# First attention of a two-layer decoder: projections and gate in three f16 products, with parts of the loop reordered

### What does this kernel compute?

```python
h = rms_norm(x, norm1_w)
qkv = h @ w_qkv
q, k, v = jnp.split(qkv, 3, axis=-1)
q, k, v = (to_heads(q), to_heads(k), to_heads(v))
q = rms_norm(q, q_scale)
k = rms_norm(k, k_scale)
q, k = apply_rope(q, k, S, Dh)
gamma = jax.nn.sigmoid(jax.nn.silu(h @ gg_w1) @ gg_w2)
...
w_m = w_m * decay[None, None] * gamma[:, None, None, :, 0]
q_mem = jnp.einsum('bhqk,bhkd->bhqd', w_m, k)
...
attn = jnp.einsum('bhqd,bhkd->bhqk', q, k) * scale
attn = jnp.where(swa_masked[None, None], -jnp.inf, attn)
attn = jax.nn.softmax(attn, axis=-1)
attn_out = jnp.einsum('bhqk,bhkd->bhqd', attn, v)
```

### Which lines change?

`h` and the folded weights are each held as a rounded f16 value and the f16 remainder, the weights times `W_SCALE` (256). A product is the sum of three f16 products, and the scale is taken out where ScalarE reads the result. ScalarE rounds h and the weights, VectorE subtracts to get the remainders. On VectorE the rotary stands ahead of the division of the mixed values, and the normalisation of the next tile, one tile further ahead, stands before the squares. On TensorE and ScalarE the turned keys and queries and the masked keys come before the turned mix.

```diff
                 def gate_hidden(t):
-                    pe.wait_ge(hT_in, t + 1)
+                    pe.wait_ge(h_split, t + 1)
...
-                    for c in range(C):
-                        i = nc.tensor.matmul(gq_ps[0:GG, 0:P], gg1[:, c, :], hT[:, t % 2, c, :], start=c == 0, stop=c == C - 1)
+                    for n, (w, x) in enumerate(((g_high, h_high), (g_low, h_high), (g_high, h_low))):
+                        for c in range(C):
+                            i = nc.tensor.matmul(gq_ps[0:GG, 0:P], w[:, c, :], x[:, t % 2, c, :], start=n == 0 and c == 0, stop=n == 2 and c == C - 1)
...
-                    for c in range(C):
-                        nc.tensor.matmul(score_ps[:, 0, :], hT[:, t % 2, c, :], wqkv[:, c, 0:2 * D], start=c == 0, stop=c == C - 1)
+                    terms = ((h_high, w_high), (h_high, w_low), (h_low, w_high))
+                    for n, (x, w) in enumerate(terms):
+                        for c in range(C):
+                            nc.tensor.matmul(score_ps[:, 0, :], x[:, t % 2, c, :], w[:, c, 0:2 * D], start=n == 0 and c == 0, stop=n == 2 and c == C - 1)
                     for b in range(2):
-                        for c in range(C):
-                            for par in range(2):
...
+                        for n, (x, w) in enumerate(terms):
+                            for c in range(C):
+                                for par in range(2):
...
                 def turn_k(t):
                     pe.wait_ge(roped, t + 1)
+                    pe.wait_ge(h_split, min(t + 2, NT))
...
-                    if k >= 0:
-                        turn_mix(k)
                     if 0 <= k + 2 < NT:
                         turn_k(k + 2)
                         turn_q(k + 2)
                         gate_keys(k + 2)
+                    if k >= 0:
+                        turn_mix(k)
...
+                act.wait_ge(folded, 1)
+                act.activation(w_high[:, :, :], wqkv[:, :, :], ACT.Copy)
+                act.activation(g_high[:, :, :], gg1[:, :, :], ACT.Copy).then_inc(w_highs, 1)
...
+                    if 0 <= k + 2 < NT:
+                        bring_k(k + 2)
+                        bring_q(k + 2)
                     if k >= 0:
                         bring_mix(k)
                     if 0 <= k + 2 < NT:
-                        bring_k(k + 2)
-                        bring_q(k + 2)
                         bring_gated(k + 2)
...
+                dve.wait_ge(w_highs, 1)
+                dve.tensor_tensor(w_low[:, :, :], wqkv[:, :, :], w_high[:, :, :], ALU.subtract)
+                dve.tensor_tensor(g_low[:, :, :], gg1[:, :, :], g_high[:, :, :], ALU.subtract).then_inc(folded, 1)
...
+                def split_h(t):
+                    dve.wait_ge(hT_in, t + 1)
+                    dve.tensor_tensor(h_low[:, t % 2, :, :], hk_ps[:, 0:C * P].rearrange("p (c t) -> p c t", c=C), h_high[:, t % 2, :, :], ALU.subtract).then_inc(h_split, 1)
...
+                norm_x(0)
                 for k in range(-4, NT):
-                    if k + 4 < NT:
-                        norm_x(k + 4)
+                    if 0 <= k + 3 < NT:
+                        split_h(k + 3)
                     if 0 <= k + 1 < NT:
                         shift(k + 1)
                     if 0 <= k + 3 < NT:
                         gate_product(k + 3)
-                    if k == -2:
-                        squares(1)
+                    if 0 <= k + 2 < NT:
+                        rotary(k + 2)
                     if k >= 0:
                         norm(k)
                     if 0 <= k + 2 < NT:
                         scale_eye(k + 2)
-                        rotary(k + 2)
-                    if 0 <= k + 3 < NT and k != -2:
+                    if k + 5 < NT:
+                        norm_x(k + 5)
+                    if 0 <= k + 3 < NT:
                         squares(k + 3)
```

More of the change, by code:

```diff
@@ L384, in layer0_attention @@
         h = sc.sb("h", [P, 2, D])
-        hT = sc.sb("hT", [P, 2, C, P])
+        h_high = sc.sb("h_high", [P, 2, C, P], F16)
+        h_low = sc.sb("h_low", [P, 2, C, P], F16)
+        w_high = sc.sb("w_high", [P, C, 3 * D], F16)
+        w_low = sc.sb("w_low", [P, C, 3 * D], F16)
+        g_high = sc.sb("g_high", [P, C, GG], F16)
+        g_low = sc.sb("g_low", [P, C, GG], F16)
         gate_t = sc.sb("gate_t", [GG, 2, P])
@@ L416, in layer0_attention @@
         folded = s("folded")
-        hTs, hT_in = s("hTs"), s("hT_in")
+        hTs, hT_in, h_split = s("hTs"), s("hT_in"), s("h_split")
+        w_highs = s("w_highs")
         gate1, gate_tanh, gate_silu, gate2, gammas = s("gate1"), s("gate_tanh"), s("gate_silu"), s("gate2"), s("gammas")
@@ L482, in _ @@
                 feed_w.pad(pool)
-                pool.wait_ge(folded, 1)
+                pool.wait_ge(folded, 2)
                 for t in range(NT):
@@ L495, in _ @@
                 pe.sem_inc(mixed, 2)
-                pe.wait_ge(folded, 1)
+                pe.wait_ge(folded, 2)
                 def turn_h(t):
@@ L522, in make_qkv @@
                         pe.wait_ge(shifted, t)
-                    for c in range(C):
-                        nc.tensor.matmul(score_ps[:, 0, :], hT[:, t % 2, c, :], wqkv[:, c, 0:2 * D], start=c == 0, stop=c == C - 1)
+                    terms = ((h_high, w_high), (h_high, w_low), (h_low, w_high))
+                    for n, (x, w) in enumerate(terms):
+                        for c in range(C):
+                            nc.tensor.matmul(score_ps[:, 0, :], x[:, t % 2, c, :], w[:, c, 0:2 * D], start=n == 0 and c == 0, stop=n == 2 and c == C - 1)
                     for b in range(2):
-                        for c in range(C):
-                            for par in range(2):
-                                heads = wqkv[:, c, 2 * D:3 * D].rearrange("p (h r d) -> p r h d", r=2, d=HD)[:, par, :, :]
-                                i = nc.tensor.matmul(score_ps[par * S:(par + 1) * S, 1, b * P:(b + 1) * P].rearrange("p (h d) -> p h d", d=HD),
-                                                     hT[:, t % 2, c, b * S:(b + 1) * S], heads, start=c == 0, stop=c == C - 1, skip_group_check=True)
+                        for n, (x, w) in enumerate(terms):
+                            for c in range(C):
+                                for par in range(2):
+                                    heads = w[:, c, 2 * D:3 * D].rearrange("p (h r d) -> p r h d", r=2, d=HD)[:, par, :, :]
+                                    i = nc.tensor.matmul(score_ps[par * S:(par + 1) * S, 1, b * P:(b + 1) * P].rearrange("p (h d) -> p h d", d=HD),
+                                                         x[:, t % 2, c, b * S:(b + 1) * S], heads, start=n == 0 and c == 0, stop=n == 2 and c == C - 1,
+                                                         skip_group_check=True)
                     i.then_inc(qkvs, 1)
@@ L653, in bring_h @@
                         act.wait_ge(qkvs, t - 1)
-                    act.activation(hT[:, t % 2, :, :], hk_ps[:, 0:C * P].rearrange("p (c t) -> p c t", c=C), ACT.Copy).then_inc(hT_in, 1)
+                    act.activation(h_high[:, t % 2, :, :], hk_ps[:, 0:C * P].rearrange("p (c t) -> p c t", c=C), ACT.Copy).then_inc(hT_in, 1)
                 def gate_curve(t):
                     act.wait_ge(gate1, t + 1)
-                    act.activation(gate_t[:, t % 2, :], gq_ps[0:GG, 0:P], ACT.Tanh, scale=0.5).then_inc(gate_tanh, 1)
+                    act.activation(gate_t[:, t % 2, :], gq_ps[0:GG, 0:P], ACT.Tanh, scale=0.5 / W_SCALE).then_inc(gate_tanh, 1)
                 def gate_end(t):
@@ L663, in gate_end @@
                         act.wait_ge(eyes, t - 1)
-                    act.activation(gam[:, t % 2, 0:1], gq_ps[:, P:P + 1], ACT.Tanh, scale=0.25).then_inc(gammas, 1)
+                    act.activation(gam[:, t % 2, 0:1], gq_ps[:, P:P + 1], ACT.Tanh, scale=0.25 / W_SCALE).then_inc(gammas, 1)
                 def bring_qkv(t):
@@ L672, in bring_qkv @@
                         act.wait_ge(mixed, t)
-                    act.activation(qk[:, t % 2, :], score_ps[:, 0, :], ACT.Copy)
+                    act.activation(qk[:, t % 2, :], score_ps[:, 0, :], ACT.Copy, scale=1 / W_SCALE)
                     for par in range(2):
                         half = slice(par * S, (par + 1) * S)
-                        i = act.activation(vk[half, t % VR, :, :, par, 0:HD], score_ps[half, 1, 0:D].rearrange("p (b h d) -> p b h d", b=2, d=HD), ACT.Copy)
+                        i = act.activation(vk[half, t % VR, :, :, par, 0:HD], score_ps[half, 1, 0:D].rearrange("p (b h d) -> p b h d", b=2, d=HD),
+                                           ACT.Copy, scale=1 / W_SCALE)
                     i.then_inc(qkv_in, 1)
@@ L746, in _ @@
                 for c in range(C):
-                    dve.tensor_scalar(wqkv[:, c, :], wqkv[:, c, :], n1[:, c:c + 1], None, ALU.mult)
-                    dve.tensor_scalar(gg1[:, c, :], gg1[:, c, :], n1[:, c:c + 1], None, ALU.mult)
```

(9 more changed lines are left out.)

### What did one profiled run look like?

How to read it: one execution, slowest core, us unless ns; L and a number is a source line. 1 busy time by engine, 2 the same in 40 slices (tenths; PEclk the granted TensorE clock), 3 DMA queues, 4 the chain that set the end, 5 groups by cost and what they waited for, 6 DMA issues and landing times. The chain is left out here.

```text
span 1426.2 us, 27861 instructions
## 1 busy us (share of the span) xinstructions
PE 1178.2 (83%) x10719; PEld 774.2 (54%) x10758; DVE 893.3 (63%) x1699; ACT 571.7 (40%) x1014; POOL 443.8 (31%) x423
## 2 busy tenths in 40 slices
PE   2688884779889689977999999999968979985664
PEld 1455553436556467754666666666635557762332
DVE  3466654354253257654756867856558879976886
ACT  1455554343342267642332433332212346653222
POOL 3655551233331200001223232322336631112332
PEclk9899997889999889987999999999989989995778
DMA  7100000000000203216122121222100000000000
GB/s 246 22 2 2 1 2 1 0 1 1 1 1 1 64 23 83 68 39 205 60 69 65 62 76 60 67 69 73 47 0 0 0 2 3 3 2 0 16 15 30
DMA packets 53984, 52.88 MB, mean 37 GB/s; under 512 B 27550, under 2 KB 39656, under 8 KB 53864
## 3 DMA queue, kind: packets, MB, share of 16 engines
q1 hardware_dynamic: 52728, 51.20, 11.7%
q10 hardware_dynamic: 1136, 0.03, 0.0%
HBM read 48.86 MB, written 2.36 MB: 36 GB/s over the span
## 5 line engine op out<-in xcount | busy, mean ns | idle before, releaser
L1667 POOL TENSOR_TENSOR moe_h_low<-moe_hid,moe_h_high 128x512 f16<-128x512 f32 x96 | 112.0, 1166 | 285.9 <-ACT moe_h_high L1791 285.9
L1786 ACT ACTIVATE moe_sg<-moe_slot_ps 128x512 f32<-128x512 f32 x96 | 57.2, 596 | 222.4 <-PE moe_slot_ps L1693 215.1
L1693 PE MATMUL moe_slot_ps<-moe_z_high,w_high 128*128 128x512 f16 x384 | 115.6, 383 | 0.0
L1693 PE MATMUL moe_slot_ps<-moe_z_high,w_low 128*128 128x512 f16 x384 | 115.1, 382 | 0.0
L1693 PE MATMUL moe_slot_ps<-moe_z_low,w_high 128*128 128x512 f16 x384 | 114.8, 381 | 0.0
L1863 DVE SCALAR_TENSOR_TENSOR moe_tmp<-moe_slot_ps,moe_sg 128x512 f32<-128x512 f32 x96 | 66.1, 688 | 75.4 <-PE moe_slot_ps L1693 72.9
L1701 PE MATMUL moe_out_ps<-w_high,moe_h_high 128*128 128x256 f16 (+1 forms) x384 | 105.2, 274 | 7.1 <-POOL moe_h_low L1667 7.1
L1701 PE MATMUL moe_out_ps<-w_low,moe_h_high 128*128 128x256 f16 (+1 forms) x384 | 105.3, 274 | 0.0
L1701 PE MATMUL moe_out_ps<-w_high,moe_h_low 128*128 128x256 f16 (+1 forms) x384 | 105.3, 274 | 0.0
L344 POOL TENSOR_TENSOR rr<-rr,cst 128x32 f32<-128x32 f32 x16 | 87.4, 5460 | 2.3
L1867 DVE TENSOR_TENSOR moe_hid<-moe_tmp,moe_wide_w 128x512 f32<-128x512 f32 x96 | 71.1, 741 | 24.4 <-issue 15.8
(11 more groups left out here) (347 smaller groups left out, 2982.2 us busy)
## 6 DMA issues: line engine op xcount, KB each, us to landing
moe_wide_w<-moe_shared_weights SPq DMA_DIRECT2D x64, 192.0 KB, 2.7
moe_wide_w<-moe_shared_weights SPq DMA_DIRECT2D x64, 128.0 KB, 2.9
moe_wide_w<-moe_shared_weights SPq DMA_DIRECT2D x64, 64.0 KB, 2.7
x_up_raw<-in_L_ffn_w_dram SPq DMA_DIRECT2D x16, 192.0 KB, 3.0
x_up_raw<-in_L_ffn_v_dram SPq DMA_DIRECT2D x16, 192.0 KB, 3.8
x_down_raw<-in_L_ffn_w_dram SPq DMA_DIRECT2D x8, 384.0 KB, 5.1
X<-in_x_dram SPq DMA_DIRECT2D x4, 512.0 KB, 4.9
mem<-in_L_attn_mem_w_dram SPq DMA_DIRECT2D x2, 1024.0 KB
```

What stands on the lines that cost most here:

```text
L1667: pool.tensor_tensor(h_low[:, k % 2, :], hid[:, k % 2, :], h_high[:, k % 2, :], ALU.subtract).then_inc(lows, 1)
L1693: i = nc.tensor.matmul(slot_ps[:, b, x, :], ws[:, c, x, chunk_at(n)], zs[:, g % 2, c, :], start=k == 0, stop=k == 3 * C - 1)
L1786: act.activation(sg[:, k % 2, :], slot_ps[:, k % 2, 0, :], ACT.Silu, scale=1 / W_SCALE).then_inc(silu, 1)
```

### How fast was the old version?

| | before |
|---|---|
| median of three runs | 1434.25 us (1428.79 to 1434.69) |
| profiled execution, its own time | 1428.19 us |
| span of its profile | 1426.2 us |
| TensorE busy | 1178.2 us (83%) |
| VectorE busy | 893.3 us (63%) |
| ScalarE busy | 571.7 us (40%) |
| GpSimd busy | 443.8 us (31%) |

### What was expected?

No engine was full; a ring through the projections, ScalarE's copies, VectorE and the scores was taken to bound each turn. 1434.25 - 13 (turns) + 2 (start) = 1423 us, range 1412 to 1434; faster 0.65, same 0.26, slower 0.09.

### What happened to the run time?

The edit saved 1.2% of the run time.

| | before | after |
|---|---|---|
| median | 1431.52 us (1427.71 to 1434.69, 4 runs) | 1411.85 us (1411.38 to 1413.95, 4 runs) |
| profiled execution, its own time | 1428.19 us | 1411.45 us |
| span of its profile | 1426.2 us | 1409.5 us |
| TensorE busy | 1178.2 us | 1169.8 us |
| VectorE busy | 893.3 us | 892.0 us |

The ratio after to before is 0.9879, with a 95% interval of 0.986 to 0.9898: about 17 us less. The medians lie 19.7 us apart; two of the four executions of the kernel before took 1427.7 and 1428.8 us and two 1434.3 and 1434.7 us, so its median lies between two groups, and a difference of a few microseconds is better read from two profiles. The two profiles lie 16.7 us apart, and 15.9 us of that is there before the next block begins: its first copy on ScalarE starts at 241.94 us before and at 226.05 us after.

A forecast was written before the change was run, and what follows sets the result against it.

The forecast's parts named there:

- 13 turns of the loop shortened by 1.0 us each: First attention's turns that hold a projection: each was forecast to shorten by 1.0 us, together 13 us.
- The projections: TensorE, each turn: f16 matmuls replacing about 3.0 us of f32 work were to save about 0.45 us.
- The start: Before the first tile: rounding and subtracting the weights adds 3.7 us, mostly hidden, so 2 us counted.
- The statistics and GpSimd's powers: Work at the start, said to hide most of the 3.7 us added for the weights.
- The ring: First attention's turn: projections wait for the previous tile's shifted scores, sharing one PSUM buffer; 12.06 us a turn.
- Normalising ahead of the squares: VectorE's order: said to take away TensorE's wait at the turning, where 1.27 us was idle.
- The copies of keys ahead of the mix: Keys and queries copied before the mix; with the earlier normalising, scores could begin about 0.6 us sooner.
- the split on VectorE: Added ahead of the row maximum: said to add 0.4 us, so the row maximum gains only 0.3 us.
- 0.3 us there and 0.3 us at the mixed values: Two gains a turn: row maximum 0.3 us sooner, and the later wait for mixed values about 0.3 us shorter.
- The term for the order: Gain a turn from the new instruction order: 0.3 us at the row maximum, about 0.3 us at the mixed values.
- the figure from which the sum set out: Whole kernel before the change: 1434.25 us, from which 13 us was taken and 2 us added.

### Why was the prediction wrong?

The direction was right and the size was not: it said 11 us less, 1423 us, from 13 turns of the loop shortened by 1.0 us each, less 2 us lost at the start. Measured were 1411.85 us, a ratio of 0.9879 to the kernel before, just under the range of 1412 to 1434 us.

The main cause of the gain is a shorter ring (a chain of waits that closes on itself) that binds every turn of the attention loop: projections on TensorE, the copies of q and k, values and squares on ScalarE, the masked keys, then the turning of h, the scores, the turned probabilities, the mix and the next projections. It went from 12.03 to 10.79 us a turn. The f16 products in the old order made it 11.28 us, so they give 0.75 us; the old f32 products with only the keys moved ahead of the mix made it 11.54 us, so that move gives 0.49 us. The two add up, and 13 turns of 1.24 us are 16.1 us, against 15.9 us up to the next block and 16.7 us over the whole of the two profiles.

Point by point:

- **The projections were said to save 0.45 us a turn; they save 0.75.** This mis-sized term is the first step that failed, worth 13 x 0.3 = 3.9 us. The old time, 3.0 us, was read rightly (3.06 to the copy behind it). The new one was put at 2.4 to 2.7 us from a bound of overlapping instructions, and it took 2.30. The six wide f16 matmuls took 1.39 us (128.57 to 129.96) where two f32 ones had taken 1.91 (135.10 to 137.01); the 24 short ones took 0.91 us to the start of the copy where eight f32 ones had taken 1.15. The Trainium skill, page "FP8 and Floating Point Precision", section "TensorE Precision Notes", says that true FP32 takes four passes through the array; three passes for four would make 1.91 us into 1.43 us, an estimate from that page, and the trace agrees with 1.39 us for the wide ones.
- **The start was said to cost 2 us; it cost nothing by the third tile.** The work on the weights delayed TensorE's first instruction by 3.5 us, about the 3.7 us forecast for it. With the f16 products in the old order the first row maximum came 4.0 us late and the third 2.5 us late, so the cost is real, and not far from the 2 us. The new order alone brought the first 4.0 us forward (44.32 us against 48.30) and the third 1.05 us; with both, the third stands at 71.38 us as before. That the order also shortens the start was missed: in the old order the first tile's rotary stood behind the squares of the second tile and began at 40.89 us, and with the order alone it began at 33.27 us. The statistics and GpSimd's powers, which were to hide the work on the weights, hid none of it: for the first tiles they had ended by 10.6 us, and the work on the weights ran from 15.4 to 19.1 us.
- **The ring was said to run through VectorE, from the shifted scores to the next projections.** In the kernel before the subtraction of the row maximum ended at 134.07 us, 1.03 us before the projections began at 135.10, so it was not what they waited for.
- **Normalising ahead of the squares was said to take away the wait at the turning of h.** It takes nothing: the changed kernel still waits 1.01 us there (1.27 before), and with that move undone it took 1411.2 us and kept its turn of 10.79 us. The profile had named the normalised h as what ended the wait, because it ended at 141.60 us and the masked keys at 141.48; but that h is of the next turn. With the move undone TensorE began the turning at 134.39 us, before VectorE began to write that h at 134.50. The wait was for the masked keys, whose copy frees the PSUM buffer.
- **The copies of keys ahead of the mix were said to bring the scores 0.6 us sooner, and the split on VectorE to take half of that back.** The first half is nearly right: 0.49 us. The second is not: with the split done twice, 0.42 us more ahead of the row maximum, the turn stayed 10.79 us. So the row maximum is beside the ring and not a link of it. What the prediction summed as 0.3 us there and 0.3 us at the mixed values is one effect of 0.49 us; from the scores to the next projections nothing changed (4.73 and 4.74 us).

So the projections and the start were misjudged by about 6 us together, in the same direction. The term for the order, 0.6 us a turn, was 0.11 us (1.4 us in all) too large, and close partly by luck: of its reasons only the keys ahead of the mix held. Of the 11 us between forecast and median these terms make about 4.5. Most of the rest lies in the figure from which the sum set out: 1434.25 us was one of the two longer executions of the kernel before, and the profiled one took 1428.19 us, from which the 16.1 us of the turns lead to 1412.1 us; the profiled execution of the changed kernel took 1411.45 us.

### What carries over to other kernels?

In a loop in which no engine is full, cut one turn at the starts of the instructions that must follow one another, in both kernels, and compare the pieces: here two of five changed, and they gave the whole difference. Before believing a releaser that the profile names, ask in the source which tile it works on. The Trainium skill, page "Perfetto Trace Analysis", section "Optimization Strategy", likewise tells one to find which semaphore a gap waits on and says that it may help to check the data flow in the source. Here that check would have shown that the h that ended at 141.60 us belonged to the next turn. On an engine that runs in order, a copy whose reader comes late (0.60 us for the turned mix) should stand behind one that frees a buffer for which another engine waits (the masked keys): that alone gave 0.49 us a turn.

### What did the hardware show that was not expected?

- The short projections (64 stationary and 128 moving columns, the output in either half of its partitions) did 24 f16 matmuls in 0.91 us, 38 ns each, though each stands in the trace as about 220 ns: they overlap for most of their time, so a mean of one says little about a row of them.
- In one execution of the kernel before with only the keys moved ahead of the mix, a later stretch that the move does not touch ran at a mean granted clock of 0.90 instead of 1.00 and took 33.3 us instead of 30.7 for the same 156 matmuls. A change of a few tenths of a per cent can be covered by that.
